# Two expert weight pieces split during the attention, gate loads issued first, and the first rounded column in halves

## The edit

The first column of the rounding is scaled, clamped and masked in halves, half by half, and TensorE does three products of the identity while it waits. The attention takes 12 jobs instead of 8: the eight `w2`, and the two experts of each of pieces 5 and 6, three jobs in each of groups 0 to 2, two in group 3, one in the fifth group (group 4), none after. The gate's load and the first four pieces are issued ahead of the last row stores. In the expert stage pieces 5 and 6 are loaded as high and low parts (4 MB instead of 2), after pieces 4 and 7 and ahead of `w2`, and are not split there.

```diff
+BY_LOAD = (5, 6)
+WITH_HIGH = tuple(q for q in range(UP_PIECES) if q not in BY_LOAD)
...
@@ round_codes
         def _(pe):
+            for _ in range(3):
+                pe.matmul(ps[7][:, 0:2 * P], ident[:, :], ident[:, :].unsqueeze(1).to_broadcast([P, 2, P]), start=True, stop=True)
...
-                act.activation(y[:, n % 3, :], XT[:, n % CB, :], ACT.Copy,
-                               scale=quant.inv[:, n // CB, n % CB:n % CB + 1]).then_inc(s_y, 1)
+                for h in (halves if n == 0 else [slice(0, TOK)]):
+                    act.activation(y[:, n % 3, h], XT[:, n % CB, h], ACT.Copy,
+                                   scale=quant.inv[:, n // CB, n % CB:n % CB + 1]).then_inc(s_y, 1)
...
+            def round_up(n):
+                if n == 0:
+                    for i in range(2):
+                        clamp(n, i)
+                        power(n, i)
+                        magic(n, i)
+                    return
+                for step in (clamp, power, magic):
+                    for i in range(2):
+                        step(n, i)
...
@@ attention
-        def w2_half(u):
-
-            return slice(0, I) if u.b == 3 else slice(I, 2 * I) if u.b == 13 else None
+        turns_of_jobs = [(w, k) for w in range(PAIRS) for k in range(3 if w + 1 < PAIRS else 2)] + [(PAIRS, 1)]
...
+        def half_of_job(u):
+
+            k, later = job(u, (2, 6, 13)), job(u, (3, 8, 14))
+            return (k, 0) if k is not None else None if later is None else (later, 1)
+
+        def source(n):
+
+            if n < E:
+                return io["w2"][n, :, :].rearrange("(k p) n -> p k n", p=P), IB
+            q, e = BY_LOAD[(n - E) // PIECE], (n - E) % PIECE
+            return io[("w1", "w3")[q % 2]][q // 2 * PIECE + e, :, :].rearrange("(k p) n -> p k n", p=P), CB
...
+                def load_job(u):
+                    n = job(u, (0, 4, 9))
+                    if n is not None:
+                        if n:
+                            sp.wait_ge(split_stored, 16 * 2 * n)
+                        weight, k = source(n)
+                        sp.dma_start(w2_low[:, :].bitcast(F32).rearrange("p (k n) -> p k n", k=k), weight).then_inc(d_w2, 16)
+
+                def store_job(u):
+                    n = job(u, (3, 8, 14))
+                    if n is not None:
+                        sp.wait_ge(s_w2_low, 2 * n + 2)
+                        for name, part in (("split_high", w2_high), ("split_low", w2_low)):
+                            sp.dma_start(io[name][n, :, :], part[:, :].bitcast(F32)).then_inc(split_stored, 16)
...
@@ Experts
+    def load_split(self, sp, io):
+        sp.wait_ge(self.split_stored, 16 * 2 * (E + PIECE * len(BY_LOAD)))
+        for k, q in enumerate(BY_LOAD):
+            i, e = self.place(q)
+            stored = slice(E + k * PIECE, E + (k + 1) * PIECE)
+            for part, name in ((self.high, "split_high"), (self.low, "split_low")):
+                sp.dma_start(part[:, i, e, :].bitcast(F32), io[name][stored].rearrange("e p n -> p e n")).then_inc(self.up_loaded[q], 16)
...
@@ gate_layer
+                sp.dma_start(gate[:, :, 0:E], io["w_gate"].rearrange("(k p) n -> p k n", p=P)).then_inc(d_gate, 16)
+                experts.load_up(sp, io, range(0, UP_PIECES // 2))
                 for name in ("rows_x", "sums"):
                     sp.dma_start(io[name][(B - 1) * S:B * S, :], X[:, B - 1, :]).then_inc(experts.stored, 16)
-                sp.dma_start(gate[:, :, 0:E], io["w_gate"].rearrange("(k p) n -> p k n", p=P)).then_inc(d_gate, 16)
-                experts.load_up(sp, io, range(0, UP_PIECES // 2))
...
@@ moe_layer
-                experts.load_up(sp, io, range(UP_PIECES // 2, UP_PIECES))
+                experts.load_up(sp, io, WITH_HIGH[UP_PIECES // 2:])
+                experts.load_split(sp, io)
                 experts.load_w2(sp, io)
...
-                pe.wait_ge(experts.s_lo, UP_PIECES - len(BY_PE))
+                pe.wait_ge(experts.s_lo, len(WITH_HIGH) - len(BY_PE))
+                for q in BY_LOAD:
+                    pe.wait_ge(experts.up_loaded[q], 32)
...
-                for q in range(4, UP_PIECES):
+                for q in WITH_HIGH[UP_PIECES // 2:]:
                     experts.split_high(act, q)
...
                 experts.split_low(dve, 4)
-                experts.split_low(dve, 5)
-                experts.split_low(dve, 6)
```

More of the change, by code:

```diff
@@ L163, in build @@
         if stop > 3:
-            for name in ("w2_high", "w2_low"):
-                io[name] = nc.dram_tensor(name, (E, P, 2 * I), F32, kind="Internal").ap()
+            for name in ("split_high", "split_low"):
+                io[name] = nc.dram_tensor(name, (E + 2 * PIECE, P, 2 * I), F32, kind="Internal").ap()
         io["centred"] = nc.dram_tensor("centred", (2 * PAIRS, P, PIECES, UW), F32, kind="Internal").ap()
@@ L182, in build @@
                     rows_stored = nc.alloc_semaphore(name="rows_stored")
-                    w2_stored = nc.alloc_semaphore(name="w2_stored")
-                    layer(quant_layer, row_stats, quant, rows_stored, w2_stored)
+                    split_stored = nc.alloc_semaphore(name="split_stored")
+                    layer(quant_layer, row_stats, quant, rows_stored, split_stored)
         args.pop("XT")
         if stop > 5:
-            experts = Experts(ctx, sbuf, nc, rows_stored, w2_stored)
+            experts = Experts(ctx, sbuf, nc, rows_stored, split_stored)
             layer(gate_layer, experts)
@@ L1448, in constants, with quant_layer @@
         return ins
-def quant_layer(row_stats, quant, rows_stored, w2_stored, nc, io, sem, sbuf, **args):
+def quant_layer(row_stats, quant, rows_stored, split_stored, nc, io, sem, sbuf, **args):
     args = dict(nc=nc, io=io, sem=sem, sbuf=sbuf, **args)
@@ L1459, in quant_layer @@
             round_codes(inner, xq, quant, **args)
-        attention(xq, row_stats, quant, rows_stored, w2_stored, **args)
+        attention(xq, row_stats, quant, rows_stored, split_stored, **args)
 def round_codes(ctx, xq, quant, nc, io, sem, sbuf, X, XT, small, ident, ps, col, cols):
@@ L1469, in round_codes @@
     HALF = TOK // 2
+    halves = [slice(h * HALF, (h + 1) * HALF) for h in range(2)]
     y = sbuf(ctx, "y0", [P, 3, TOK], BF16)
@@ L1528, in _, with clamp, power, magic @@
         def _(dve):
[L1529 to L1538, removed]
+            def clamp(n, i):
+                dve.wait_ge(s_y, n + 2 if n else i + 1)
+                h = halves[i]
+                dve.tensor_scalar(y[:, n % 3, h], y[:, n % 3, h], FP8_MAX, -FP8_MAX, ALU.min, ALU.max).then_inc(s_clamp, 1)
+            def power(n, i):
+                dve.wait_ge(s_clamp, 2 * n + i + 1)
+                h = halves[i]
+                dve.tensor_scalar(p2[:, n % 2, h].bitcast(U16), y[:, n % 3, h].bitcast(U16), 0x7F80, None,
+                                  ALU.bitwise_and).then_inc(s_power, 1)
+            def magic(n, i):
                 if n >= 2:
                     dve.wait_ge(s_z, (n - 1) * TILES)
[L1541 to L1544, removed]
+                dve.wait_ge(s_power, 2 * n + i + 1)
+                h = halves[i]
+                dve.tensor_scalar(m[:, n % 2, h], p2[:, n % 2, h], FP8_MIN_NORMAL, ROUND, ALU.max, ALU.mult
+                                  ).then_inc(s_magic, 1)
+            def round_up(n):
[8 more added lines that the diff above has]
+                        step(n, i)
             def copied(n):
@@ L1577, in in_steps, with attention @@
                 stage(Pair(step - lag))
-def attention(xq, row_stats, quant, rows_stored, w2_stored, nc, io, sem, sbuf, X, XT, small, ident, ps, col, cols):
+def attention(xq, row_stats, quant, rows_stored, split_stored, nc, io, sem, sbuf, X, XT, small, ident, ps, col, cols):
     ctx = ExitStack()
@@ L1639, in context, with job @@
             return b if 0 <= b < B else None
-        def w2_half(u):
-            return slice(0, I) if u.b == 3 else slice(I, 2 * I) if u.b == 13 else None
+        turns_of_jobs = [(w, k) for w in range(PAIRS) for k in range(3 if w + 1 < PAIRS else 2)] + [(PAIRS, 1)]
+        def job(u, steps):
+            turn = (u.w, steps.index(u.b)) if u.b in steps else None
+            return turns_of_jobs.index(turn) if turn in turns_of_jobs else None
+        def half_of_job(u):
[6 more added lines that the diff above has]
+            return io[("w1", "w3")[q % 2]][q // 2 * PIECE + e, :, :].rearrange("(k p) n -> p k n", p=P), CB
         def piece(u, first, every, count):
@@ L1687, in store_rows @@
                         sp.dma_start(io[name][u.b * S:(u.b + 1) * S, :], X[:, u.b, :]).then_inc(rows_stored, 16)
-                in_steps([(load_w2, 0), (load_weights, 0), (load_context, 0), (store_w2, 0), (store_rows, 7)])
+                in_steps([(load_job, 0), (load_weights, 0), (load_context, 0), (store_job, 0), (store_rows, 7)])
             @block.tensor
@@ L1825, in prepare @@
                         weights.rows_high(act, u.w + 1, i)
```

(29 more changed lines are left out.)

## The program it belongs to

```python
def _div_clamp_fp8(x, scale):
    y = jnp.clip(x.astype(jnp.float32) / scale, -FP8_MAX, FP8_MAX)
    y = y.astype(jnp.bfloat16).astype(jnp.float32)
    return _fp8_roundtrip(y)
...
def _L1_ffn_ref(hidden_states, w_gate, w1, w3, w2):     # E, TOPK, H, I = 8, 2, 256, 512
    x = hidden_states.reshape(-1, H)                    # 2048 rows
    logits = SOFTCAP * jnp.tanh(x @ w_gate / SOFTCAP)
    probs = jax.nn.softmax(logits, axis=-1)
    _, idx = jax.lax.top_k(probs, TOPK)
    mask = jax.nn.one_hot(idx, E, dtype=probs.dtype).sum(-2)
    weights = probs * mask
    for e in range(E):
        h = jax.nn.silu(x @ w1[e]) * (x @ w3[e])
        out = out + h @ w2[e] * weights[:, e:e + 1]
```

## Baseline

| | us |
|---|---|
| median of 3 runs | 1423.85 (1423.57 to 1427.4) |
| profiled execution, its span | 1423.34, 1421.6 |
| busy PE, VectorE, ScalarE, GpSimd | 1319.8, 1077.4, 944.5, 904.3 |
| rounding stage: ScalarE's first scaling begins | 345.02 |
| gate stage: issue of row stores, gate, first weight load | 1157.02, 1157.86, 1158.38 |
| expert stage: first and last high split end | 1167.00, 1193.69 |

### One profiled run, no edit

One profiled execution on the slowest core, in us unless ns is written; L12 is line 12 of the kernel. 1 busy time (PEld: TensorE's weight loads), 2 busy tenths in 40 slices (PEclk: granted clock), 3 DMA queues, 4 the chain that ended last, 5 costly groups with the idle time before them and its releaser, 6 DMA issues. The chain is left out here.

```text
span 1421.6 us, 28335 instructions
## 1 busy us (share of the span) xinstructions
PE 1319.8 (93%) x8469; PEld 1096.3 (77%) x8469; DVE 1077.4 (76%) x2576; ACT 944.5 (66%) x3180; POOL 904.3 (64%) x1093
## 2 busy tenths in 40 slices
PE   9998888895799999999999999999999977999992
PEld 4445566663499999999999999899998855889881
DVE  5898758896788888888998888888888847444443
ACT  3997547775578887888887777777777846332331
POOL 4996237774177687786887766766767832455542
PEclk9999889998999999999999999999999999999996
DMA  9321110000101002002020020010100258576764
GB/s 342 154 119 59 36 46 2 2 2 1 60 2 63 28 1 98 2 31 71 23 79 33 1 90 2 24 67 2 46 1 27 71 174 300 134 170 159 165 160 133
DMA packets 55160, 105.83 MB, mean 74 GB/s; under 512 B 5053, under 2 KB 33669, under 8 KB 52709
## 3 DMA queue, kind: packets, MB, share of 16 engines
q1 hardware_dynamic: 46100, 84.90, 17.4%
q0 software_dynamic: 7488, 10.23, 4.5%
q10 hardware_dynamic: 1424, 8.91, 1.5%
HBM read 75.58 MB, written 28.44 MB: 73 GB/s over the span
## 5 line engine op out<-in xcount | busy, mean ns | idle before, releaser
L1852 ACT ACTIVATE pr_<-ps,neg_ 128x128 f32<-128x128 f32 x512 | 181.3, 366 | 64.9 <-DVE neg_ L1987 64.9
L1869 ACT ACTIVATE y<-ps,invsm 128x128 bf16<-128x128 f32 x512 | 146.4, 369 | 61.5 <-PE ps L1767 61.3
L1922 POOL TENSOR_TENSOR rstd<-var,half 128x6 f32<-128x6 f32 x128 | 172.5, 1347 | 10.1 <-POOL var L1917 0.2
L1933 POOL TENSOR_TENSOR z<-t,m 128x512 fp32r<-128x512 f32 x128 | 148.9, 1163 | 3.3 <-DVE t L2013 3.3
L1917 POOL TENSOR_TENSOR var<-stat,deps 128x6 f32<-128x6 f32 x128 | 26.2, 205 | 182.6 <-DVE stat L1967 182.5
L1749 PEld LDWEIGHTS ps<-qkt 128*128 128x128 f32 x1024 | 134.0, 191 | 10.4 <-ACT qkt L1836 2.8
L1778 PE MATMUL ps<-phi,z 128*128 128x256 f32 x512 | 138.2, 303 | 1.2 <-POOL z L1933 1.2
L1749 PE MATMUL ps<-qkt 128*128 128x128 f32 x1024 | 135.3, 275 | 2.5 <-ACT qkt L1844 2.4
L1926 POOL TENSOR_TENSOR pr_<-pr_,rec_ 128x512 f32<-128x512 f32 x128 | 133.6, 1043 | 1.4 <-DVE rec_ L1994 1.4
L1767 PE MATMUL ps<-XT 128*128 128x256 f32 x512 | 131.8, 380 | 2.8 <-ACT XT L1860 2.8
L1778 PE MATMUL ps<-plo,z 128*128 128x256 f32 x512 | 127.2, 279 | 0.0
(11 more groups left out here) (352 smaller groups left out, 4035.0 us busy)
## 6 DMA issues: line engine op xcount, KB each, us to landing
f_w_low<-w_low SPq DMA_DIRECT2D x39, 512.0 KB, 3.7
centred<-raw_weights ACTq DMA_DIRECT2D x8, 1024.0 KB, 3.9
w_low<-w_dram SPq DMA_DIRECT2D x8, 1024.0 KB, 10.6
aw_st<-centred SPq DMA_DIRECT2D x7, 1024.0 KB, 6.0
raw_weights<-wself_dram SPq DMA_DIRECT2D x4, 1024.0 KB, 13.8
raw_weights<-wcross_dram SPq DMA_DIRECT2D x4, 1024.0 KB, 15.1
w_rest<-w_dram SPq DMA_DIRECT2D x8, 512.0 KB, 3.9
w_high<-w_top SPq DMA_DIRECT2D x8, 512.0 KB, 2.7
```

Of the source, the lines that this page charges most:

```text
L1852: ins = act.activation(pr[:, u.par, h, :], bS[:, h * S:(h + 1) * S], ACT.Exp, bias=neg[:, u.par, h:h + 1], accum_out=tot[:, u.par, h:h + 1])
L1869: ins = act.activation(y[:, u.par, h * S:(h + 1) * S], bO[:, h * S:(h + 1) * S], ACT.Copy, scale=invsm[:, head:head + 1])
L1922: pool.tensor_tensor(rstd[:, u.par, 0:6], v, half[:, :], ALU.pow).then_inc(s_rstd, 1)
L1933: pool.tensor_tensor(z[:, u.par, :], t[:, u.par, :], m[:, u.par, :], ALU.subtract).then_inc(s_z, 1)
```

## Expected

VectorE was taken to pace the rounding, TensorE the attention, ScalarE's split to end the gate stage, and VectorE's splits to delay the expert stage's first transpose. 1.7 + 1.0 + 2.6 - 0.5 = 4.8 us gain: 1419.0 us, range 1416.0 to 1422.5.

## Measured

Slower: a run takes 0.62% more time than it did.

The changed kernel takes 1434.71 us (median of 9 runs, 1430.87 to 1437.85) beside 1426.37 us for the kernel before in the same runs (1422.68 to 1430.13): ratio 1.0062, 95% interval 1.0046 to 1.0079. The forecast was 1419.0 us with a range up to 1422.5.

A forecast was written before the change was run, and what follows sets the result against it.

The forecast's parts named there:

- the eight added half pieces of the attention: Attention: work for ScalarE and GpSimd alone, which have room but sit beside weight preparations; 0.5 us of new stalls allowed.
- The way to no gain that was named: Extra 2 MB delays first gathers and second matrix past loop start, added halves stall every self group; whole gain gone, 1424.5 us.
- The rounding: Rounding stage: first column in halves starts TensorE earlier, removing VectorE's idle 1.84 us less extra instructions; 1.7 us gain.
- The gate stage: Gate stage: row stores behind the loads, so the first piece ScalarE awaits lands about 1 us earlier; 1.0 us gain.
- The expert stage: Expert stage: two of VectorE's three splits go, then piece 7's copy and first gathered rows limit; 2.6 us gain.

## Afterwards

### Why the prediction was wrong

**The main cause: a store that stood behind a context load on the sync engine.** The prediction counted the eight added half pieces of the attention as work for ScalarE and GpSimd only, saw that both have room, and allowed 0.5 us. This is the step that failed. The trace shows 10.7 us more in the attention: ScalarE idle for 10.35 us until a job's weight arrives, TensorE idle for 8.74 us behind it, and a granted clock of 0.50 (1.2 GHz, the lower of its two levels) for 6.8 us, 2.9 of them after TensorE had gone on. The work itself fits, as was said: with every context load issued two batches later and the same twelve jobs, the attention takes 751.5 us against 750.6 before, and the kernel 1421.44 us instead of 1434.71. With one job moved out of the fourth self group (group 3) instead, it takes 750.1 us, and the kernel 1420.48 in one run. What the prediction did not check is the order in which the sync engine issues. All jobs share one buffer, so a load follows the stores of the job before it. In the kernel before there was one job per group, with its store at the end and the next load in the next group. In the group that also loads the context (the raw inputs of the cross heads, through a ring of four buffers) that store left 11.3 us late, but the next half was due only 17.1 us after it, and nothing waited. With two jobs in that group the first store again stood behind a context load until GpSimd freed a buffer, and left 12.5 us after the job was done; with the context loads later it left within 0.1 us. The next job's first half was due three batches after the first job's last, and its load, which must follow that store, came too late for it.

**The way to no gain that was named, at 1424.5 us.** It had stalls in every self group, from the added halves themselves, and a late second weight matrix, priced together at the size of the gain, 4.8 us. There was one stall, in one group, with another cause and twice that size.

**The rounding: 1.7 us expected, 1.0 to 2.7 seen, mechanism right.** The first column in halves and three early products of TensorE were to remove VectorE's wait of 1.84 us for TensorE's first products. That wait is gone, and up to the first product of the attention the stage is 1.92 us shorter (31.56 to 29.64). The granted clock, 0.50 when the stage begins, rose to 1.00 after 5.0 us of it in all five traces with the new rounding, and after 6.9 to 8.4 us in the three with the old; what the halves and the early products each brought was not measured. Only 1.0 us of the gain was left at the first exponential in the two profiled executions: the clock granted to TensorE fell to 0.50 from 383 to 386 us in the changed kernel, in the first units of the attention, and in the trace of before it stayed at 1.00. In two further traces with the old rounding the clock falls there too, and the stage takes 43.6 and 44.7 us up to that exponential; with the new rounding it was 42.0 or 42.1 in all five traces. So the gain lies between 1.0 and 2.7 us by the execution.

**The gate stage: 1.0 us expected, 1.8 us seen, but not in every execution.** With the loads ahead of the row stores, ScalarE's wait for the first piece fell from 4.15 to 2.39 us and the stage from 10.7 to 8.9. Five of the six traces with the new order have 8.6 to 8.9 us. The sixth, of the kernel with only that order changed, has 10.7: its first piece was there 7.64 us after the issue, where the others took 5.5 to 5.9. That execution was the third slowest of ten (1426.99 us, median 1423.71), and over the ten runs the ratio to the kernel before is 0.9987, interval 0.9973 to 1.0002, so no gain of the order alone is shown. What makes that latency differ is open.

**The expert stage: 2.6 us expected, 0.9 us seen, mis-sized because of the gather.** VectorE's two splits did go, and the copy of piece 7 ended at 1208.0, when the loop could have begun. But its first transpose had to wait until 1210.4 for the rows of the first tile, which landed 5.9 us after their gather was issued. The prediction named the gather as the next limit and took it as ready by then, as it was in the kernel before, where it landed after 4.0 us; it left out that the 2 MB more of weights keep the DMA engines busy beyond that moment. With the second weight matrix (`w2`, for the down products) held back until the gather had landed, on top of the later context loads, the rows were there after 3.1 us and the loop began 1.9 us sooner, but its first down product waited 5.06 us for the matrix. The Trainium skill says in "DMA: Bandwidth & Descriptors", under "Issuing engines are not separate DMA queues", that transfers issued from different engines run on the same 16 DMA engines and interleave; the trace agrees, with 5.9 us against 3.1 for one gather.

**What the parts are worth without the stall.** The rounding and the gate order alone, in the kernel before, give 0.9952 (interval 0.9935 to 0.9969); the whole change with the context loads later gives 0.9954 (0.9941 to 0.9966). By the traces of these two, the moved splits save 1.0 us in the expert stage and cost 0.8 us in the attention and 0.5 us in the loop. So the part of the change that caused the loss shows no gain without it either, though a gain or loss of up to some 3 us would not show in these intervals.

**Open.** The traces add up to 3 to 5 us of gain for the rounding and the gate order, the times to 7. The runs of the kernel before lie 5 to 7 us apart within one comparison, and no trace here shows one stage that holds the rest. The stall does not explain the whole loss either: the changed kernel and the same kernel with later context loads differ by 13.3 us in their medians, and by 9.8 in the attention. The tail of the changed kernel is 2.9 us longer than before's in its one trace: the last accumulating stores started up to 6.37 us apart there, where 4.4 to 5.3 us is usual. Single slow ones occur in other traces too (6.31 us in the kernel before), and the other seven tails are 38.2 to 39.2 us. Whether the longer tail belongs to the change is not shown.

### What to carry to other kernels

Before work is added beside a busy engine, check three things: the engines' room, the order of issue on the engine that moves its data, and when its buffer comes back. A load or store behind a wait for something else is late by that wait, and a single buffer turns a late store into a late load. When a wait is taken away, read from the trace when the next thing will be ready under the new traffic, not under the old.

### What was not expected of the hardware

- One idle stretch of TensorE cost more than its own length: in 8.74 us without work the granted clock fell from 1.00 to 0.50 and stayed there for the first 2.9 us of work, and the attention lost 9.8 us against the same jobs without the stall.
- A gather of 128 rows landed 5.9 us after its issue beside weight loads at about 410 GB/s, and after 3.1 us without them.
- The first 1 MB weight piece landed 5.5 to 7.6 us after its issue in six traces, with the same order of loads ahead of it.
